# Giving the low part of the keys a signal of its own, between two engines that share a PSUM bank

**Profile.** The page is one execution under the profiler, slowest core; times in us unless marked ns, Lnnn a source line. Parts: engine busy times, 40 slices in busy tenths (PEclk is TensorE's granted clock), DMA queues, the critical chain, the costliest instruction groups (busy, mean ns, idle before and its releaser), DMA issues.

```text
span 2333.4 us, 48794 instructions
## 1 busy us (share of the span) xinstructions
PE 2260.8 (97%) x16126; PEld 1650.5 (71%) x16126; DVE 1829.5 (78%) x3390; ACT 1761.8 (76%) x3389; POOL 1720.7 (74%) x1610
## 2 busy tenths in 40 slices
PE   5879999999999999999999999999999999999998
PEld 2457777777567777777847777777765777777774
DVE  7676688887668888888657888888866788888888
ACT  5568888888657888888756888888865788888874
POOL 7994459998369999999728999999945454444465
PEclk8999999999999999999999999999999999999999
DMA  6312113332102332233301233323310212222422
GB/s 205 119 55 65 37 54 108 108 107 92 55 26 102 109 107 95 105 108 108 109 1 59 105 109 108 108 99 108 109 55 1 71 66 65 71 72 72 153 91 99
DMA packets 59275, 204.13 MB, mean 87 GB/s; under 512 B 8752, under 2 KB 9840, under 8 KB 59120
## 3 DMA queue, kind: packets, MB, share of 16 engines
q1 hardware_dynamic: 41696, 138.93, 18.4%
q10 hardware_dynamic: 17424, 63.45, 6.8%
HBM read 135.24 MB, written 67.11 MB: 87 GB/s over the span
## 4 chain that ended last, share of the span: by engine, by line
PE 85%; DVE 5%; ACT 3%; issue 1%; DVEq 0%; ACTq 0%
PE acc L1310 19%; PE acc L1312 19%; PE acc L1311 19%; PE et L1176 9%; PE emx L1164 5%; PE acc L1229 3%; PE wrk L1164 3%; PE acc L1221 2%; PE wrk L1199 1%; PE wrk L1201 1%; PE wrk L1200 1%; PE wrk L1189 1%; DVE qs L912 1%; DVE ks L912 1%; ACT qs L573 1%
## 5 line engine op out<-in xcount | busy, mean ns | idle before, releaser
L1310 PE MATMUL acc<-vh,ph 128*128 128x257 f16 x4096 | 1120.2, 273 | 1.8 <-DVE vl L929 1.1
L1312 PE MATMUL acc<-vh,pl 128*128 128x257 f16 x4096 | 1116.2, 272 | 0.0
L1311 PE MATMUL acc<-vl,ph 128*128 128x256 f16 x4096 | 1110.8, 271 | 0.0
L493 ACT ACTIVATE ph<-et 128x512 f16<-128x512 f32 x1024 | 611.2, 597 | 275.7 <-PE et L1176 269.2
L808 DVE TENSOR_TENSOR pl<-et,ph 128x512 f16<-128x512 f32 x1024 | 702.0, 686 | 141.1 <-ACT et L494 138.1
L494 ACT ACTIVATE et<-et 128x512 f32<-128x512 f32 x1024 | 606.7, 592 | 0.0
L1311 PEld LDWEIGHTS acc<-vl,ph 128*128 128x128 f16 x4096 | 401.0, 98 | 263.9
L1310 PEld LDWEIGHTS acc<-vh,ph 128*128 128x128 f16 x4096 | 400.7, 98 | 63.6 <-DVE vl L929 2.2
L1312 PEld LDWEIGHTS acc<-vh,pl 128*128 128x128 f16 x4096 | 395.3, 97 | 56.3
L405 POOL TENSOR_TENSOR ct<-cd,uw 128x512 f32<-128x512 f32 x246 | 344.5, 1421 | 90.7 <-DVE xres L902 84.1
L1176 PE MATMUL et<-qs,ks 98*128 (+1 forms) x1024 | 389.8, 381 | 8.7 <-DVE pl L808 8.6
(11 more groups left out here) (190 smaller groups left out, 2826.3 us busy)
## 6 DMA issues: line engine op xcount, KB each, us to landing
xres<-in_x SPq DMA_DIRECT2D x139, 512.0 KB, 4.6
out<-xres ACTq DMA_DIRECT2D x121, 512.0 KB, 2.6
xin<-in_x SPq DMA_DIRECT2D x110, 512.0 KB, 3.7
xr<-in_x SPq DMA_DIRECT2D x7, 512.0 KB, 7.6
out<-xr SPq DMA_DIRECT2D x6, 512.0 KB, 2.6
out<-xr SPq DMA_DIRECT2D x2, 256.0 KB, 2.1
osb<-in_L_conv_conv_w SPq DMA_DIRECT2D x1, 256.0 KB, 7.8
osb<-in_L_conv_v_w SPq DMA_DIRECT2D x1, 256.0 KB, 7.8
```

Source lines behind the costliest of these rows:

```text
L493: ops.activation(ph[:, t % 4, :], et[t % 2][:, :], ACT.Exp)
L1310: mm(acc[it][:, 0:C + 1], ph[:, tt % 4, pt], vh[:, tt, 0:C + 1], start=tt == 0, stop=False)
L1311: mm(acc[it][:, 0:C], ph[:, tt % 4, pt], vl[:, tt, :], start=False, stop=False)
L1312: last = mm(acc[it][:, 0:C + 1], pl[:, tt % 4, pt], vh[:, tt, 0:C + 1], start=False, stop=tt == JT - 1)
```

**Old kernel.**

- time, median of 3 runs: 2334.91 us (2334.65 to 2338.2)
- span of the profiled execution: 2333.4 us
- TensorE matmul busy: 2260.8 us, 97%
- VectorE busy: 1829.5 us, 78%
- ScalarE busy: 1761.8 us, 76%
- GpSimd busy: 1720.7 us, 74%
- L910, L912 (VectorE, copy and low parts), L571 to L573 (ScalarE, high parts): 32 times each: 8 chunks in 4 images

**Reference program.**

```python
def att(x, q_w, q_b, k_w, k_b, v_w, v_b, gamma):
    q = conv1x1(x, q_w, q_b).reshape(B, -1, N)      # 32 channels
    k = conv1x1(x, k_w, k_b).reshape(B, -1, N)      # 32 channels
    v = conv1x1(x, v_w, v_b).reshape(B, C, N)
    energy = jnp.einsum('bdi,bdj->bij', q, k)
    attn = jax.nn.softmax(energy, axis=-1)
    out = jnp.einsum('bcj,bij->bci', v, attn).reshape(B, C, H, W)
    return gamma * out + x

def forward(x, ...):
    out = bilinear_resize(x, H // 2, W // 2)
    out = relu(bn(conv1x1(out, conv1_w), bn1_s, bn1_b))
    out = att(out, ...)
    out = relu(bn(out, bn2_s, bn2_b))
    out = bn(conv1x1(out, conv2_w), bn3_s, bn3_b)
    return relu(bilinear_resize(out, H, W) + x)
```

**Change tried.** ScalarE signals `qk_hi` twice for a chunk: behind the keys' high part, and behind the third high part as before. VectorE waits for the first signal ahead of its copy and the keys' low part, and for the second one ahead of the queries' low part. The operations and their order on each engine stay as they were.

```diff
                 ps = acc[bank_of(b, "qk", ck)]
-                ops.activation(ks[0:2 * D, cs], ps[0:2 * D, :], ACT.Identity, bias=qkb[0:2 * D, :])
+                ops.activation(ks[0:2 * D, cs], ps[0:2 * D, :], ACT.Identity, bias=qkb[0:2 * D, :]).then_inc(qk_hi, 1)
                 ops.activation(qs[0:2 * D, cs], ps[2 * D:4 * D, :], ACT.Identity, bias=qkb[2 * D:4 * D, :])
                 ops.activation(qs[2 * D:3 * D, cs], ps[2 * D:3 * D, :], ACT.Identity,
                                bias=qkb[2 * D:3 * D, :]).then_inc(qk_hi, 1)
...
                 cs = slice(ck * IB, (ck + 1) * IB)
-                dve.wait_ge(qk_hi, b * NB + (ck + 1))
                 ps = acc[bank_of(b, "qk", ck)]
+                dve.wait_ge(qk_hi, b * (2 * NB) + (2 * ck + 1))
                 ops.tensor_copy(ks[2 * D:3 * D, cs], ks[0:D, cs])
-                for t, r in ((ks, slice(D, 2 * D)), (qs, slice(2 * D, 3 * D))):
-                    last = ops.scalar_tensor_tensor(t[r, cs], ps[r, :], qkb[r, :], t[r, cs], ALU.add, ALU.subtract)
-                last.then_inc(qk_done, 1)
+                r = slice(D, 2 * D)
+                ops.scalar_tensor_tensor(ks[r, cs], ps[r, :], qkb[r, :], ks[r, cs], ALU.add, ALU.subtract)
+                dve.wait_ge(qk_hi, b * (2 * NB) + (2 * ck + 2))
+                r = slice(2 * D, 3 * D)
+                ops.scalar_tensor_tensor(qs[r, cs], ps[r, :], qkb[r, :], qs[r, cs], ALU.add, ALU.subtract).then_inc(qk_done, 1)
```

**Estimate beforehand.** TensorE was taken to bound the kernel, in the entries too. About 3.4 us an entry, 10 us for three, plus 1 us in the first image made 11 us, taken as 10: 2325 us, range 2321 to 2331 us.

**After the run.** The edit saved 0.58% of the run time.

The kernel takes 2321.57 us, the median of 5 runs (2320.76 to 2323.43), against 2334.91 us; the ratio is 0.9942 with an interval of 0.993 to 0.9954. That is 13.3 us less, where the interval reaches from 10.7 to 16.3 us. Two lines were added, so that TensorE's lines are numbered two higher than before, and the queries' low part is L915.

The account below looks back on a forecast made before the run.

Parts of the forecast that it names:

- What bounds the entries: In the entries TensorE bounds; its standing for the low parts counts, not their chain, which gets about 1.06 us a chunk shorter.
- Chunk 0, 1.0 us of the 1.7 us stand: At an entry's chunk 0 TensorE waits 1.7 us for the queries' copy; about 1.0 us of shortening counts in full.
- Middle chunks, 0.4 us each: In an entry's middle chunks TensorE's stand of 0.2 to 0.3 us goes, plus some 0.15 us for a full pipeline.
- 2.4 us for all that follows chunk 0: Over six middle chunks of an entry, 1.5 us of standing and some 0.15 us a chunk go: some 2.4 us.
- The first image, 1 us: VectorE is late with other work in five of eight chunks there; 1 us is counted, for the last chunk.
- the next wait behind: Another wait behind the shortened one may keep a little, so 10 us is taken from the sum of 11 us.
- Nothing given back in the attention behind an entry: The attention blocks behind an entry are TensorE's own work, so none of the gain is given back later.
- The way to the slower side: VectorE and ScalarE reading one PSUM bank stretch by half: chain 0.3 us later in 27 chunks, 2343 us; slower had chance 0.03.

**Why the prediction was right, and where it was too small.**

- **What bounds the entries.** I said that TensorE does, and that only its standing counts, not the chain's length. Shown. The chain of a middle chunk, from the keys' high part to the end of the last low part, got 1.04 us shorter, and the step from one middle chunk to the next only 0.40 us. With the copy alone started early the chain is only 0.30 us shorter, and two thirds of the entries' gain are there already (8.00 of 12.03 us). At chunk 0, where TensorE stands longest, the shortening counts in full.
- **The main cause of the 13.3 us.** VectorE's copy and the keys' low part no longer wait for two ScalarE operations on the queries, so in the entries of images 2 to 4 TensorE stands for the low parts, and for what follows them on VectorE, far less. That is 12.03 us, 4.03 + 4.07 + 3.93. With both signals given but VectorE waiting for the second as before, the kernel took 2335.89 us against 2335.56 us, and the entries were as long as before.
- **Chunk 0, 1.0 us of the 1.7 us stand.** Right: 1.04 to 1.05 us in each of the three entries, and 0.7 us of standing is left. With the early start at chunk 0 alone it was 1.05 us and nothing behind it.
- **Middle chunks, 0.4 us each.** Right for the five steps between the products of chunks 1 and 6: 1.98 us in the second entry. The stand in the trace is 0.2 to 0.3 us; the rest is the matmul behind it, which found no full pipeline. That last part was an estimate; the sum fits it, but no run takes it apart.
- **The step that failed: 2.4 us for all that follows chunk 0.** Six waits were counted, at 0.4 us, and the entry ended for me with the last. Measured were 2.98 us. The two steps at the end gave 0.69 and 0.32 us, 1.01 us where I had 0.4. Of the 0.69 us some 0.49 are chunk 6's own wait for its low parts: its first maxima start 5.60 us behind its product in place of 6.09. The rest comes from two other operations of VectorE, which TensorE waits for too. VectorE works in order, so they stand behind the low parts of chunks 6 and 7 and came earlier with them: the maximum of `am` (the largest values of the first convolution, from which TensorE makes a bound), and the low part of the first values, which frees their PSUM bank. The timeline of before (start us, us, operation, idle before) has both:

```profile
664.52 0.17 DVE L945 TENSOR_REDUCE am<-am 128x2 f32<-128x16 f32 x1
...
664.82 1.02 PE L1259 MATMUL wrk<-wva,am 128*1 128x256 f32 x4 [0.33 <-DVE am L945]
...
671.74 0.75 DVE L929 SCALAR_TENSOR_TENSOR vl<-acc,vg,vh 128x512 f16<-128x512 f32 x1
...
671.90 0.60 PE L1142 MATMUL et<-ks,qm 96*128 96x512 f16 x2
...
672.54 1.59 PEld L1229 LDWEIGHTS acc<-wvt,a 128*128 128x128 f32 x8 [0.47 <-DVE vl L929]
672.55 1.99 PE L1229 MATMUL acc<-wvt,a 128*128 128x256 f32 x8
```

  And after:

```profile
658.76 0.17 DVE L947 TENSOR_REDUCE am<-am 128x2 f32<-128x16 f32 x1
...
659.06 1.02 PE L1261 MATMUL wrk<-wva,am 128*1 128x256 f32 x4
...
665.48 0.75 DVE L931 SCALAR_TENSOR_TENSOR vl<-acc,vg,vh 128x512 f16<-128x512 f32 x1
...
666.14 0.60 PE L1144 MATMUL et<-ks,qm 96*128 96x512 f16 x2
666.58 1.89 PE L1231 MATMUL acc<-wvt,a 128*128 128x256 f32 x8
```

  Before, the values' products began at 672.55, 0.06 us behind the end of that low part (672.49); after, the low part ended at 666.23, ahead of the products at 666.58. For the values' bank it is read from the timelines only.

  The maximum of `am` has experiments behind it. Counted from chunk 6's product, it comes 0.69 us earlier in the change, 0.42 with the copy alone started early and 0.34 with VectorE started behind ScalarE's second operation, and the step from chunk 6 to 7 is shorter by 0.69, 0.41 and 0.33 us. TensorE's product with it starts 0.13 us behind its end before (664.69, 664.82) and after (658.93, 659.06), so this step still hangs on VectorE after the change, though the wait has become too short to be listed.
- **The first image, 1 us.** Not settled to better than 1 us. In its last chunk the time from the product to the first row maximum behind it is 4.88 us in place of 5.93 us, 1.05 us less, and TensorE's longest wait behind it fell from 4.15 to 3.10 us. But right behind it the granted clock falls to 0.5, in the kernel before for 10.24 us, in the one after in two stretches of 3.41 us, and in the other kernels for 6.83 us; what this does to the time can't be told from one profile of each. With the same 6.83 us, the stretch from the last product to the first attention product is 17.72 us with the full early start at the last chunk, 18.44 and 19.13 us with a shorter one, and 19.05 and 19.49 us with none, so the direction is as forecast and the size stays open.
- **The rest that I held back for "the next wait behind", 1 us.** Not of that size: of the listed waits in the second entry 0.7 us is left, at chunk 0, and by my estimate some 0.3 us behind chunk 6 (last section).
- **Nothing given back in the attention behind an entry.** Right: over the second image's attention the lead of the new kernel goes from 6.08 to 5.91 us.
- **The way to the slower side, that two engines reading one PSUM bank hinder each other.** It didn't happen: the keys' low part takes 744 ns in the median before and after, ScalarE's second operation 685 and 683 ns. My price for it, a chain 0.3 us longer than before, was too high besides: it stretched all three of ScalarE's operations and the queries' low part, while only ScalarE's second and third run beside VectorE's read of the bank. Half as long again they add 0.68 us, less than the 1.06 us that the early start saves. The low part reads partitions 32 to 63 of the bank, ScalarE at that time partitions 64 to 127. The Trainium skill, page "PSUM — Partial Sum Buffer", section "PSUM bank collisions raise a hardware error", says that two engines may be at one bank at once as long as they are in different quadrants of 32 partitions. By that rule the change costs nothing here, and the trace agrees, with those durations.

**What to carry to other kernels.**

A signal behind several operations makes its receiver wait for all of them; give the first result its own, and the receiver works beside the sender. Price it by the standing of the engine that sets the end and not by how much shorter the chain gets: here 1.06 us of chain were worth 0.4 us at the middle chunks. And count the waits on everything that stands behind the moved operations in the same in-order queue: two such operations, not touched by the diff, gave some 0.5 us of the 2.98 us that came behind chunk 0 of an entry.

**What the runs showed of the hardware.**

The copy of the keys' high part, float16 in SBUF, takes 0.28 us alone, and up to 0.90 us in the later entries when GpSimd is at work on SBUF. A copy that begins within GpSimd's operation there ends 0.15 to 0.16 us behind that operation's end, whenever it began. Timeline of after, then of the kernel before:

```profile
643.15 1.15 POOL L445 TENSOR_TENSOR above<-above,kd 32x512 f32<-32x512 f32 x1
643.55 0.90 DVE L910 COPY ks<-ks 32x512 f16<-32x512 f16 x1
644.38 1.26 POOL L447 TENSOR_TENSOR kd<-above 32x512 f16<-32x512 f32 x1
644.46 0.74 DVE L912 SCALAR_TENSOR_TENSOR ks<-acc,qkb,ks 32x512 f16<-32x512 f32 x1
```

```profile
648.02 1.15 POOL L445 TENSOR_TENSOR above<-above,kd 32x512 f32<-32x512 f32 x1
648.93 0.40 DVE L910 COPY ks<-ks 32x512 f16<-32x512 f16 x1 [1.20 <-ACT qs L573]
```

GpSimd's 1.15 us end at 644.30, the copy at 644.45; before, they ended at 649.17 and 649.33. The low part behind it, one input from PSUM and one from SBUF, begins 0.08 us into GpSimd's next operation and takes its 0.74 us. The Trainium skill, page "SBUF — State Buffer", section "Who interferes with whom", tells of a pair of SBUF ports that GpSimd shares with VectorE, which a copy can take in a 2-port mode and which the one that starts first holds for its whole instruction; by that rule a copy that starts within GpSimd's operation waits for its end, and these traces agree. The earlier start makes the copy meet GpSimd's operation earlier, so that it stands longer at three of the eight chunks of an entry, 0.5 us each. At chunks 2 and 4 this costs nothing in the change, since TensorE gets to its maxima later than the low parts end. At chunk 6 it does cost, as the maximum of `am` stands behind it on VectorE and TensorE's product follows that maximum by 0.13 us. The product starts 0.50 us behind the maxima matmul ahead of it (658.56 to 659.06), where two neighbours start 0.22 us apart, so some 0.3 us an entry is my estimate of what is lost there; no run took it away.
